# Masking the first layer's attention probabilities on GpSimd instead of adding mask products to its scores

## The chip, the core and the metric

The kernel runs on one core of a Trainium2 chip. Its engines work side by side, each in the order of its own queue, and wait for one another on semaphores: TensorE (PE in the profile; PEld is its weight load), VectorE (DVE), ScalarE (ACT), GpSimd (POOL) and SyncE (SP), which issues most transfers. The metric is the time of one execution on the device in microseconds (us), as the median of several runs; lower is better.

## The reference

Two transformer layers over 2048 positions of 256 features. Each layer is attention and a mixture of experts, each behind a layer norm and added to the residual. The change is in the first layer's attention, 16 heads of 16 features:

```python
scores = jnp.einsum('bhtd,bhsd->bhts', q, k) * scale
neg = jnp.finfo(scores.dtype).min
causal = jnp.triu(jnp.full((Tn, Tn), neg, dtype=scores.dtype), k=1)
probs = jax.nn.softmax(scores + causal, axis=-1)
y = jnp.einsum('bhts,bhsd->bhtd', probs, v)
```

So a position sees itself and earlier positions alone: probabilities of later keys are zero. The second layer's attention has the same mask and a linear position bias.

## The kernel before

**Attention of a layer.** The 16 heads go in four groups of four, the 2048 queries in four blocks of 512 (`NB`), the keys in tiles of 128. Two passes run interleaved. The first pass finds each query's largest score: `step_mm` multiplies queries by keys (line 807) and adds the mask in the diagonal tile by a product with `tri` (line 811); `step_max` reduces on VectorE (line 1086). After a block's last step comes a "row" step: the maxima are transposed on TensorE (line 788), copied by VectorE (line 1097), split by GpSimd into three bf16 parts (`split_max`, lines 569 to 577) and written by three DMAs from GpSimd's queue (line 581) into extra rows of `q_stack`. So the second pass's products give scores with the maximum already taken off.

The second pass goes by units: `UNITS` lists (block b, key tile j, width w) with j from 0 to 4b + 3, 40 units a group, 160 a layer, counted here 0 to 159. In a unit `scores` computes the four heads' scores for w queries, two heads (a half) at a time (line 823), keys in the partitions and queries in the free dimension. The last four tiles of a block, j >= 4b, are the diagonal units, with w = 512, 384, 256 and 128; there each head's first 128 columns get a mask product, `tri` times the bf16 identity, onto the same PSUM bank (line 827). ScalarE takes the exponential of each half (line 673) into one of four slots of `probs`. `values` multiplies the probabilities with `v_all` (line 839), which also holds a column of ones for the sums. After a block's last unit `output` on VectorE transposes and divides (lines 1103 to 1114) and GpSimd stores the block by a DMA (`store_y`, line 588).

**What sets the order.** `schedule()` plans TensorE's queue ahead of time from rough costs: for unit k it puts the scores of unit k + 1, both halves, then the values of unit k, and fills in steps of the first pass where they are ready. TensorE walks this list, `SCHEDULE`. `side_order()` keeps its steps and puts each block's output behind the next step; VectorE, GpSimd and SyncE walk that shorter list, `SIDE_ORDER`. GpSimd takes of it the row steps and the stores. Right behind row 3 it also adds the output bias to the residual in four instructions (`add_row`, line 551). Rows and outputs are counted 0 to 15 in a layer, four a group.

**Waits.** `scores` of unit k + 1 wait for the exponential of the same half of unit k (`at_exp`), since they write the same banks; `values` of unit k wait for both exponentials of unit k; the exponential of unit k waits for the values of unit k - 2 (`at_pv`), which read its slots. A unit with j = 0 waits for its block's maxima rows (`a_row`).

Of the kernel before, what the change touches and what calls it, by code (L numbers as in the profile page):

```python
# [22 lines left out]
ALU = mybir.AluOpType  # L23
# [3 lines left out]
P = 128  # L27
# [6 lines left out]
TPB = TB // P  # L34
# [66 lines left out]
UNITS = pass_b_units()  # L101
NU = len(UNITS)
A_BLOCKS = pass_a_items()

A_STEPS = [s for b in range(NB) for s in [("max", it) for it in A_BLOCKS[b]] + [("row", b)]]
# [93 lines left out]
def side_order():  # L199


    order, waiting = [], None
    for event in SCHEDULE:
        if event[0] == "values":
            if waiting is not None:
                order.append(waiting)
                waiting = None
            k = event[1]
            b, j, _ = UNITS[k % NU]
            if j == TPB * (b + 1) - 1:  # L210
                waiting = ("output", k // NU * NB + b)
        elif event[0] == "step":
            order.append(event)
            if waiting is not None:
                order.append(waiting)
                waiting = None
    order.append(waiting)
    return order
# [33 lines left out]
def two_layers(nc, x, attn_w0, attn_w1, columns, rows, gate_up0, down0, merge0, dominant0,  # L252
               w1, w2, b2, sw1, sw2, place_q, place_k, ones, expert_of_row, out):
    with ExitStack() as ctx:
# [3 lines left out]
        def sem(name):  # L258
            return ctx.enter_context(nc.semaphore(name))

        def sems(name, n):
            return [sem(f"{name}{i}") for i in range(n)]
# [103 lines left out]
        at_place = sems("at_place", 2)  # L366
        at_score = sems("at_score", 2)
        at_exp = sems("at_exp", 2)
        at_pv = sems("at_pv", 2)
        at_ofree = sems("at_ofree", 2)  # L370
        at_dve = sems("at_dve", 2)
# [37 lines left out]
        def _(sp):  # L409
# [78 lines left out]
            for l in range(2):  # L488
                if l == 1:
                    load_places(0)  # L490
                for b in range(NB):
                    for n in range(4):
                        store_parts(l, b, n)
                        if n == 2:
                            for slot in range(2):
                                sp.wait_ge(pj_out[l][slot], 32 * (b + 1))
                            load_parts(0, b, b + 1, at_first[l][b])
                    if l == 0 and b == 1:
                        load_small()
                for slot in range(2, 4):  # L500
                    sp.wait_ge(pj_out[l][slot], 32 * NB)
                load_stack(l, 1)
                for what, n in SIDE_ORDER:
                    if what == "output":
                        if n % NB == NB - 1 and n // NB + 2 < NG:
                            sp.wait_ge(at_yn[l], n + 1)
                            load_stack(l, n // NB + 2)
                        elif l == 0 and n == NBLK - 1:
                            sp.wait_ge(at_yn[l], NBLK)
                    elif A_STEPS[n % NA][0] == "row":  # L510
                        blk = n // NA * NB + A_STEPS[n % NA][1]
                        if blk == 2:
                            sp.wait_ge(a_split[l], 3)
                            if l == 1:
                                sp.wait_ge(down_mm[0], NT // 2)
                            load_mix(l)
                if l == 0:
                    sp.wait_ge(acc_mm[0], NT // 2)
                    for n in range(4):
                        load_attn(1, n)  # L520
# [8 lines left out]
        def _(pool):  # L529
# [30 lines left out]
            def split_max(l, n):  # L560
# [18 lines left out]
                for r in range(3):  # L579
                    dst = q_stack[R_MAX[l] + r:R_MAX[l] + r + 1, n // NA % 2, b, :, :].rearrange("a h c -> a (h c)")  # L580
                    pool.dma_start(dst, mrow[:, s, r, :]).then_inc(a_row[l][s], 16)

            def store_y(l, blk):

                grp, b = blk // NB, blk % NB
                r0 = 64 * (grp % 2)
                pool.wait_ge(at_yn[l], blk + 1)
                pool.dma_start(yT[r0:r0 + 64, grp // 2, b * TB:(b + 1) * TB], y_n[0:P:2, b % 2, :]).then_inc(at_y[l][b % 2], 16)  # L588

            for l in range(2):  # L590
                for b in range(NB):
                    low_parts(l, b)
                    for n in range(PJ_ITEMS):
                        for step in early_steps(b, n):
                            if A_STEPS[step][0] == "row":
                                split_max(l, step)
                for what, n in SIDE_ORDER:
                    if what == "output":
                        store_y(l, n)
                    elif A_STEPS[n % NA][0] == "row" and n >= EARLY:  # L600
                        split_max(l, n)
                        if n // NA == 0 and A_STEPS[n][1] == NB - 1:
                            for b in range(NB):
                                add_row(l, 2 * l + 1, b, ln_xn[2 * l], TPB * (b + 1))
                if l == 1:
                    for b in range(NB):
                        add_row(2, 4, b, ln_xn[3], TPB * (b + 1))
# [119 lines left out]
        def _(pe):  # L727
# [86 lines left out]
            def scores(l, k, hh):  # L814

                grp, (b, j, w) = k // NU, UNITS[k % NU]
                if j == 0 and hh == 0:
                    pe.wait_ge(a_row[l][b % 2], 48 * (grp * 2 + b // 2 + 1))
                if k:
                    pe.wait_ge(at_exp[l], 2 * (k - 1) + hh + 1)  # L820
                for h in (2 * hh, 2 * hh + 1):
                    diag = j >= TPB * b
                    last = pe.matmul(psum[:, h, 0:w], k_stack[0:KB[l], grp % 2, j // TPB, h, j % TPB * P:(j % TPB + 1) * P],  # L823
                                     q_stack[0:KB[l], grp % 2, b, h, TB - w:TB],
                                     start=True, stop=not diag)
                    if diag:
                        last = pe.matmul(psum[:, h, 0:P], tri[:, :], ident_bf[:, :], start=False, stop=True)  # L827
                last.then_inc(at_score[l], 1)

            def values(l, k):  # L830

                grp, (b, j, w) = k // NU, UNITS[k % NU]
                blk = grp * NB + b
                if j == 0:
                    if blk:
                        pe.wait_ge(at_ofree[l], blk)
                pe.wait_ge(at_exp[l], 2 * k + 2)
                for h in range(G):
                    last = pe.matmul(psum[32 * h:32 * h + HD + 1, O_BANK, TB - w:TB], v_all[:, j, G * grp + h, :],  # L839
                                     probs[:, (2 * k + h // 2) % 4, h % 2, 0:w], start=(j == 0), stop=(j == TPB * (b + 1) - 1),  # L840
                                     skip_group_check=True)
                last.then_inc(at_pv[l], 1)
# [170 lines left out]
        def _(dve):  # L1013
# [235 lines left out]
            for l in range(2):  # L1249
                if l == 0:  # L1250
                    layer_norm(0, 0)
                    layer_norm(0, 1)
                    first_constants()
                    for b in range(2):
                        project(0, b)
                        layer_norm(0, b + 2)
                else:
                    layer_norm(2, NB - 1)
                project(l, 2)
                project(l, NB - 1)  # L1260
                for what, n in SIDE_ORDER:
                    if what == "step":
                        if n >= EARLY:
                            step_max(l, n)
                        continue
                    if n == NBLK - 1:

                        for pair in range(EARLY_OUTS):
                            add_acc(l, "out", pair)
                        layer_norm(2 * l + 1, 0)  # L1270
                    output(l, n)
                    if l == 0 and n == NBLK - NB:
                        later_constants()
                route = (route0, route1)[l]
                route(0)
                for b in range(NB):
                    if b + 1 < NB:
                        layer_norm(2 * l + 1, b + 1)
                    mixture(l, b)
                    if b == 0:  # L1280
                        add_acc(l, "out", EARLY_OUTS)
                        add_acc(l, "out", EARLY_OUTS + 1)
                    if b + 1 < NB:
                        route(b + 1)
                    if l == 0 and b:
                        layer_norm(2, b - 1)
                    add_acc(l, "down", 2 * b)
                    add_acc(l, "down", 2 * b + 1)
                    if l == 0 and b >= 2:
                        project(1, b - 2)  # L1290
# [95 lines left out]
```

## Time and profile before

| | |
|---|---|
| median of 3 runs | 1457.73 us (1456.95 to 1463.03) |
| the profiled execution | 1459.7 us |
| its span, first to last instruction | 1457.8 us |
| mean granted clock of TensorE | 0.956 |
| TensorE, VectorE, ScalarE, GpSimd busy | 94%, 66%, 47%, 14% of the span |

A row of the timeline gives the start in us from the span's start, the duration in us, the engine, the line of the kernel, the operation, what it writes and reads, how many instructions the row holds, and in brackets the idle time of the engine before it with what ended that. Rows of a table by stretch give for each engine its busy time and the number of its instructions, in the order TensorE, weight loads, VectorE, ScalarE, GpSimd, then TensorE's granted clock (1.00 is 2.4 GHz, 0.50 is 1.2 GHz), the DMA share and GB/s. The two layers' attention runs from about 77 to 546 us and from 777 to 1243 us.

### The profile page before, as it was taken

To read this page: it belongs to the slowest core of one execution; us is meant where nothing else is said; L and a number is where in the kernel's file an instruction comes from. 1 tells how busy PE (TensorE), PEld (TensorE's weight loads), DVE (VectorE), ACT (ScalarE), POOL (GpSimd) and SP (SyncE) were. 2 spreads that over 40 slices of the span, in tenths; PEclk is the share of its full clock that TensorE was granted. 3 is DMA by queue.
4 is the path that set the end of the run, shared out by engine and by line. 5 is a ranking of instruction groups with operands and counts; after the bars stand their busy time and mean duration, and the time that the engine had idled before them with its cause. 6 is when DMAs were issued, how large, how long until landed. Compare 5 with 4: busy or idle time off the path is not lost.

```text
span 1457.8 us, 20051 instructions
## 1 busy us (share of the span) xinstructions
PE 1363.5 (94%) x7816; PEld 615.4 (42%) x7816; DVE 967.9 (66%) x1985; ACT 685.1 (47%) x856; POOL 202.2 (14%) x345
## 2 busy tenths in 40 slices
PE   6869999999999998999997899999999999899998
PEld 3423334333333244656553333333333334375565
DVE  5668889888898515454358788988888861423321
ACT  3324465666666762223132355666666676313211
POOL 2311231211211100001032104112112110100000
PEclk9978999999999998999998899999999999899999
DMA  5582105205100000100147510450440000000000
GB/s 173 150 128 51 30 5 66 34 5 75 25 5 9 9 1 4 42 1 16 50 116 135 92 33 6 50 62 5 54 58 5 8 5 4 4 4 11 15 15 15
DMA packets 40345, 57.50 MB, mean 39 GB/s; under 512 B 12608, under 2 KB 31304, under 8 KB 40136
## 3 DMA queue, kind: packets, MB, share of 16 engines
q1 hardware_dynamic: 35642, 51.62, 19.8%
q0 software_dynamic: 4608, 4.60, 1.5%
q8 instruction: 62, 1.02, 0.3%
q14 instruction: 33, 0.27, 0.1%
HBM read 36.92 MB, written 14.68 MB: 35 GB/s over the span
## 4 chain that ended last, share of the span: by engine, by line
PE 83%; DVE 10%; DMA 3%; ACT 2%; issue 1%; POOL 1%; SPq 0%; DVEq 0%; ACTq 0%
PE psum L839 18%; PE psum L807 16%; PE psum L823 15%; PE psum L935 9%; PE psum L913 6%; DVE mx L1086 5%; PE psum L921 5%; PE psum L765 3%; PE psum L858 2%; DMA q_stack<-area 2%; PE psum L827 2%; PE psum L811 2%; PE psum L773 2%; PE psum L871 1%; PE psum L741 1%; DVE area L1103 1%
## 5 line engine op out<-in xcount | busy, mean ns | idle before, releaser
L1086 DVE TENSOR_REDUCE mx<-psum 128x1 f32<-128x512 f32 (+3 forms) x1120 | 679.8, 666 | 78.8 <-PE psum L811 40.5
L673 ACT ACTIVATE work<-psum 128x1024 f32<-128x1024 f32 (+3 forms) x640 | 541.8, 893 | 398.3 <-PE psum L823 259.5
L807 PE MATMUL psum<-k_stack,q_stack 108*128 108x512 bf16 (+7 forms) x1280 | 391.1, 361 | 13.3 <-DVE mx L1086 11.7
L823 PE MATMUL psum<-q_stack,k_stack 99*128 99x512 bf16 (+7 forms) x1280 | 348.7, 354 | 21.1 <-DMA q_stack<-area 19.5
L839 PE MATMUL psum<-work,v_all 128*17 128x512 f32 (+3 forms) x2560 | 297.2, 537 | 6.6 <-DVE area L1103 6.1
L807 PEld LDWEIGHTS psum<-k_stack,q_stack 96*128 96x128 bf16 (+1 forms) x1280 | 115.8, 99 | 295.9 <-DVE mx L1086 234.7
L823 PEld LDWEIGHTS psum<-q_stack,k_stack 99*128 99x128 bf16 (+1 forms) x1280 | 118.6, 99 | 166.8 <-ACT work L673 60.9
L935 PE MATMUL psum<-w_mix,work 128*128 128x256 f32 x512 | 125.8, 406 | 0.9 <-DVE work L1229 0.9
L1125 DVE TENSOR_TENSOR xs<-psum,xs 128x512 f32<-128x512 f32 x32 | 22.1, 691 | 136.6 <-PE psum L935 88.3
L935 PEld LDWEIGHTS psum<-w_mix,work 128*128 128x128 f32 x512 | 102.9, 204 | 22.0 <-issue 5.8
L811 PE MATMUL psum<-tri,ident_bf 128*128 128x128 bf16 x512 | 102.3, 226 | 0.0
L1229 DVE TENSOR_TENSOR work<-psum,work 128x512 f32<-128x512 f32 x56 | 38.7, 692 | 92.2 <-PE psum L900 91.9
L827 PE MATMUL psum<-ident_bf,tri 128*128 128x128 bf16 x512 | 99.1, 219 | 0.0
L913 PE MATMUL psum<-xT,w_mix 128*128 128x512 f32 x192 | 88.5, 607 | 1.2 <-DVE work L1220 1.2
L839 PEld LDWEIGHTS psum<-work,v_all 128*17 128x17 f32 x2560 | 42.5, 95 | 100.5 <-issue 57.9
L921 PE MATMUL psum<-xT,w_mix 128*128 128x512 f32 x160 | 81.8, 640 | 0.0
L569 POOL TENSOR_TENSOR area<-area,zeros 16x128 bf16<-16x128 f32 x32 | 14.2, 444 | 438.5 <-DVE area L1097 438.5
L558 POOL TENSOR_TENSOR work<-qk_r,work 128x512 bf16<-128x512 f32 x32 | 36.6, 1157 | 238.5 <-ACT work L640 238.5
L588 POOL DMA_DIRECT2D xT<-area x32 | 17.9, 559 | 359.0 <-DVE area L1114 358.8
L765 PE MATMUL psum<-xT,w_attn 128*128 128x512 f32 x128 | 62.8, 628 | 0.7 <-ACT xT L619 0.7
L811 PEld LDWEIGHTS psum<-tri,ident_bf 128*128 128x128 bf16 x512 | 51.9, 101 | 17.0 <-issue 4.8
L827 PEld LDWEIGHTS psum<-ident_bf,tri 128*128 128x128 bf16 x512 | 50.2, 98 | 10.5
(114 smaller groups left out, 867.4 us busy)
## 6 DMA issues: line engine op xcount, KB each, us to landing
q_stack<-q_parts SPq DMA_DIRECT2D x36, 256.0 KB, 16.0
k_stack<-k_parts SPq DMA_DIRECT2D x36, 256.0 KB, 18.0
q_parts<-work SPq DMA_DIRECT2D x32, 192.0 KB, 2.7
k_parts<-work SPq DMA_DIRECT2D x32, 192.0 KB, 2.7
xT<-area POOLq DMA_DIRECT2D x32, 128.0 KB, 2.5
q_stack<-q_parts SPq DMA_DIRECT2D x48, 64.0 KB, 2.8
k_stack<-k_parts SPq DMA_DIRECT2D x48, 64.0 KB, 2.8
xs<-x SPq DMA_DIRECT2D x4, 512.0 KB, 7.4
```

Of the source, the lines that this page charges most:

```text
L673: act.activation(probs[:, (2 * k + hh) % 4, :, 0:w], psum[:, 2 * hh:2 * hh + 2, 0:w], ACT.Exp).then_inc(at_exp[l], 1)
L765: last = pe.matmul(psum[:, bank, :], w_attn[:, which, k, m * P:(m + 1) * P], xT[:, k, b * TB:(b + 1) * TB], start=(k == 0), stop=(k == KD ...
L807: last = pe.matmul(dst, q_stack[0:KA[l], par, i // TPB, h0 + h, i % TPB * P:(i % TPB + 1) * P], k_stack[0:KA[l], par, s0 // TB, h0 + h, s0 ...
L811: last = pe.matmul(dst[:, w - P:w], ident_bf[:, :], tri[:, :], start=False, stop=True)
L823: last = pe.matmul(psum[:, h, 0:w], k_stack[0:KB[l], grp % 2, j // TPB, h, j % TPB * P:(j % TPB + 1) * P], q_stack[0:KB[l], grp % 2, b, h, ...
L827: last = pe.matmul(psum[:, h, 0:P], tri[:, :], ident_bf[:, :], start=False, stop=True)
L839: last = pe.matmul(psum[32 * h:32 * h + HD + 1, O_BANK, TB - w:TB], v_all[:, j, G * grp + h, :], probs[:, (2 * k + h // 2) % 4, h % 2, 0:w ...
L913: last = pe.matmul(psum[:, HID_BANKS[2 * (n % 2) + s], :], w[:, k, m * P:(m + 1) * P], xb(k), start=(k == 0), stop=(k == KD - 1))
L921: last = pe.matmul(psum[:, HID_BANKS[n % 4], :], w, xb(k), start=(k == 0), stop=(k == KD - 1))
L935: last = pe.matmul(dst, hidden[:, m, c0:c0 + P], w[:, m, :], start=(m == 0 and l == 0), stop=(m == mm - 1))
L1086: V.tensor_reduce(mx[:, h0:h0 + nh, i, s0 // TB], slot[:, 0:nh * w].rearrange("p (h c) -> p h c", h=nh), AX.X, ALU.max).then_inc(a_max[l], 1)
L1229: V.tensor_tensor(hidden[:, m, :], psum[:, SIDE_BANK, :], src[:, q % 2, :], ALU.mult).then_inc(hid_done[l], 1)
```

## The change

In layer 0 the second pass's diagonal units lose their mask products; layer 1 keeps them, and the first pass keeps its own in both layers. Instead GpSimd runs `affine_select` over the first 128 columns of each head's probabilities, behind the exponential: where the key's number in the tile (the partition) exceeds the query's (the column) it writes zero. One instruction handles a half (two heads, 128 x 2 x 128, f32, in place). A diagonal unit's `values` now also wait for both of its selects (`at_select`). `side_order()` puts a unit's select at the place of the unit's second half of scores; VectorE and SyncE skip these entries, and so does GpSimd in layer 1.

```diff
@@ side_order
+        elif event[0] == "scores" and event[2] == 1 and UNITS[event[1] % NU][1] >= TPB * UNITS[event[1] % NU][0]:
+            order.append(("select", event[1]))
         elif event[0] == "step":
             order.append(event)
...
+            def select(k):
+
+                for hh in range(2):
+                    pool.wait_ge(at_exp[0], 2 * k + hh + 1)
+                    p = probs[:, (2 * k + hh) % 4, :, 0:P]
+                    pool.affine_select(out=p, in_=p, compare_op=ALU.is_ge, fill=0.0, base=0,
+                                       pattern=[[0, 2], [1, P]], channel_multiplier=-1).then_inc(at_select, 1)
...
                 for what, n in SIDE_ORDER:
                     if what == "output":
                         store_y(l, n)
+                    elif what == "select":
+                        if l == 0:
+                            select(n)
...
                 for h in (2 * hh, 2 * hh + 1):
-                    diag = j >= TPB * b
+                    diag = l == 1 and j >= TPB * b
...
+                if l == 0 and j >= TPB * b:
+                    pe.wait_ge(at_select, 2 * (TPB * blk + j - TPB * b + 1))
                 pe.wait_ge(at_exp[l], 2 * k + 2)
```

How the queues stand where group 0 ends and group 1 begins. GpSimd's queue before, from the last write of row 5's maxima: row 6's split and writes, then outputs 3, 4 and 5 (what an instruction waits for stands in brackets).

```order
L581 DMA q_stack<-area 1x16x128 x2
L569 TENSOR_TENSOR area<-area,zeros 16x128 [waits a_row0_0,a_max0]
L571 TENSOR_TENSOR area<-area 16x128 [waits a_cut0]
L573 TENSOR_TENSOR area<-area,zeros 16x128 [waits a_cut0]
L575 TENSOR_TENSOR area<-area 16x128 [waits a_cut0]
L577 TENSOR_TENSOR area<-area,zeros 16x128 [waits a_cut0]
L581 DMA q_stack<-area 1x16x128 [waits a_split0]
L581 DMA q_stack<-area 1x16x128 x2
L588 DMA xT<-area 64x512 [waits at_yn0] x3
```

The same piece after the change: the selects of units 36 to 40 (two each) come first, then row 6, output 3, and then the selects of units 41 to 43.

```order
L591 AFFINE_SELECT work<-work 128x2x128 [waits at_exp0] x10
L572 TENSOR_TENSOR area<-area,zeros 16x128 [waits a_row0_0,a_max0]
L574 TENSOR_TENSOR area<-area 16x128 [waits a_cut0]
L576 TENSOR_TENSOR area<-area,zeros 16x128 [waits a_cut0]
L578 TENSOR_TENSOR area<-area 16x128 [waits a_cut0]
L580 TENSOR_TENSOR area<-area,zeros 16x128 [waits a_cut0]
L584 DMA q_stack<-area 1x16x128 [waits a_split0]
L584 DMA q_stack<-area 1x16x128 x2
L599 DMA xT<-area 64x512 [waits at_yn0]
L591 AFFINE_SELECT work<-work 128x2x128 [waits at_exp0] x6
```

So unit 41's selects stand behind a row's split and a store. TensorE's queue before, from the second half of unit 42's scores to the values of unit 41 and the steps behind them:

```order
L823 MATMUL psum<-q_stack,k_stack 128x256 [waits at_exp0]
L827 MATMUL psum<-ident_bf,tri 128x128
L823 MATMUL psum<-q_stack,k_stack 128x256
L827 MATMUL psum<-ident_bf,tri 128x128
L807 MATMUL psum<-k_stack,q_stack 128x512 [waits a_max0]
L839 MATMUL psum<-work,v_all 17x384 [waits at_exp0]
L839 MATMUL psum<-work,v_all 17x384 x3
L807 MATMUL psum<-k_stack,q_stack 128x512 [waits a_max0] x2
```

And after the change:

```order
L837 MATMUL psum<-q_stack,k_stack 128x256 [waits at_exp0]
L837 MATMUL psum<-q_stack,k_stack 128x256
L821 MATMUL psum<-k_stack,q_stack 128x512 [waits a_max0]
L855 MATMUL psum<-work,v_all 17x384 [waits at_exp0,at_select]
L855 MATMUL psum<-work,v_all 17x384 x3
L821 MATMUL psum<-k_stack,q_stack 128x512 [waits a_max0] x2
```

The two mask products are gone, the values wait for one semaphore more, and the order is otherwise as it was.

## Rows read from the trace of the kernel before

**Rows 1.** The page's first part: busy us, share of the span, instructions.
```profile
PE 1363.5 (94%) x7816; PEld 615.4 (42%) x7816; DVE 967.9 (66%) x1985; ACT 685.1 (47%) x856; POOL 202.2 (14%) x345
```

**Rows 2.** Busy times by stretch: most of layer 0's attention.
```profile
137.00:504.00 367.00, 361.03 (x2538) 132.62 (x2538) 315.58 (x547) 224.22 (x264) 64.14 (x121) 0.98 0.19 29
```

**Rows 3.** Mask products: the page's group; first and last in unit 39's scores, timeline.
```profile
L827 PE MATMUL psum<-ident_bf,tri 128*128 128x128 bf16 x512 | 99.1, 219 | 0.0
...
227.69 0.22 PE L823 MATMUL psum<-q_stack,k_stack 99*128 99x128 bf16 x1
...
228.10 0.22 PE L827 MATMUL psum<-ident_bf,tri 128*128 128x128 bf16 x1
```

**Rows 4.** Timeline, TensorE: block 1's first scores, behind units 0 to 3.
```profile
105.77 0.61 PE L823 MATMUL psum<-q_stack,k_stack 99*128 99x512 bf16 x1 [9.81 <-DMA q_stack<-area]
```

**Rows 5.** Timeline, ScalarE and TensorE: exponentials and values of unit 158.
```profile
543.60 1.09 ACT L673 ACTIVATE work<-psum 128x512 f32<-128x512 f32 x2 [0.36 <-PE psum L827]
...
545.17 1.00 PE L839 MATMUL psum<-work,v_all 128*17 128x256 f32 x16
```

**Rows 6.** Groups by line and shape, GpSimd, start of the kernel.
```profile
L534 POOL TENSOR_SCALAR_AFFINE_SELECT ident<-ident 128x128 f32<-128x128 f32 x1 | 0.3, 289 | 0.2 <-POOL zeros L532 0.2
```

**Rows 7.** Timeline, GpSimd and TensorE: row 6, output 3, values of unit 41.
```profile
232.33 0.45 POOL L569 TENSOR_TENSOR area<-area,zeros 16x128 bf16<-16x128 f32 x1 [24.68 <-DVE area L1097]
232.86 0.42 POOL L571 TENSOR_TENSOR area<-area 16x128 f32<-16x128 f32 x1
...
236.71 0.57 POOL L588 DMA_DIRECT2D xT<-area  x1
...
234.91 0.84 PE L839 MATMUL psum<-work,v_all 128*17 128x384 f32 x8
```

**Rows 8.** Timeline, ScalarE and TensorE: exponentials and values of unit 36.
```profile
219.81 1.94 ACT L673 ACTIVATE work<-psum 128x1024 f32<-128x1024 f32 x2 [1.26 <-PE psum L827]
...
223.78 0.62 PE L839 MATMUL psum<-work,v_all 128*17 128x512 f32 x4
```

**Rows 9.** Timeline, GpSimd and TensorE: end of row 8, values of unit 62.
```profile
290.39 1.48 POOL L581 DMA_DIRECT2D q_stack<-area  x3 [0.29 <-POOL area L577]
...
290.71 0.63 PE L839 MATMUL psum<-work,v_all 128*17 128x256 f32 x8
```

**Rows 10.** Timeline: unit 80's exponentials, row 10, output 7, values of unit 81.
```profile
338.12 1.94 ACT L673 ACTIVATE work<-psum 128x1024 f32<-128x1024 f32 x2 [0.79 <-PE psum L827]
...
339.15 0.45 POOL L569 TENSOR_TENSOR area<-area,zeros 16x128 bf16<-16x128 f32 x1 [25.64 <-DVE area L1097]
...
343.40 0.57 POOL L588 DMA_DIRECT2D xT<-area  x1
...
343.33 0.84 PE L839 MATMUL psum<-work,v_all 128*17 128x384 f32 x8
```

**Rows 11.** Timeline, GpSimd and TensorE: bias additions, values of unit 23.
```profile
177.05 9.25 POOL L551 TENSOR_TENSOR xs<-xs,brow 128x1024 f32<-128x1024 f32 x4
...
185.48 0.63 PE L839 MATMUL psum<-work,v_all 128*17 128x128 f32 x8
```

**Rows 12.** Three stands of TensorE (timeline), and four stretches with the granted clock.
```profile
748.48 0.34 PE L807 MATMUL psum<-k_stack,q_stack 108*128 108x384 bf16 x1 [1.86 <-DVE mx L1086]
...
39.82 1.12 PE L741 MATMUL psum<-ident,area 128*128 128x128 f32 x4 [3.03 <-ACT xT L619]
...
50.06 0.34 PE L807 MATMUL psum<-k_stack,q_stack 96*128 96x384 bf16 x1 [1.86 <-DVE mx L1086]
...
749.00:753.00 4.00, 4.00 (x9) 1.59 (x8) 2.02 (x5) 1.00 (x2) 0.72 (x1) 0.57 0.78 198
...
39.00:43.00 4.00, 3.18 (x11) 2.78 (x12) 0.21 (x1) 1.36 (x3) 1.69 (x2) 0.57 0.72 195
...
51.00:58.00 7.00, 7.00 (x36) 4.31 (x35) 5.66 (x11) 3.52 (x6) 3.69 (x4) 1.00 0.46 114
...
179.00:186.00 7.00, 6.23 (x27) 2.24 (x27) 5.09 (x10) 1.86 (x2) 7.00 (x4) 0.51 0.00 0
```

**Rows 13.** The page's group of the first pass's products.
```profile
L807 PE MATMUL psum<-k_stack,q_stack 108*128 108x512 bf16 (+7 forms) x1280 | 391.1, 361 | 13.3 <-DVE mx L1086 11.7
```

More of the change, by code:

```diff
@@ L368, in two_layers @@
         at_exp = sems("at_exp", 2)
+        at_select = sem("at_select")
         at_pv = sems("at_pv", 2)
@@ L509, in _ @@
                             sp.wait_ge(at_yn[l], NBLK)
-                    elif A_STEPS[n % NA][0] == "row":
+                    elif what == "step" and A_STEPS[n % NA][0] == "row":
                         blk = n // NA * NB + A_STEPS[n % NA][1]
@@ L1261, in _ @@
                 for what, n in SIDE_ORDER:
+                    if what == "select":
+                        continue
                     if what == "step":
```

## The prediction
> **What bounds the kernel now.** I read the engines' busy shares first, then the busy times by stretch, then the rows of single instructions in layer 0's attention. TensorE is busy 94% of the span; GpSimd only 14% [rows 1]. In the stretch that holds most of layer 0's attention, 137 to 504 us, TensorE is busy 361.0 of 367.0 us at a granted clock of 0.98, VectorE 315.6, ScalarE 224.2 and GpSimd 64.1 [rows 2]. So TensorE is the bound there: what is taken off its queue shortens the span, and what makes its queue stand lengthens it, nearly one for one. The reader should see that GpSimd's 17% is an average; what matters is what stands in its queue when a select is wanted.
>
> **What is removed: 256 mask products, 14.8 us of TensorE.** Layer 0 has 64 diagonal units (16 in each of four groups) with four mask products each, half of the 512 of line 827. The group's mean of 219 ns [rows 3] is the length of one with its pipeline, not its price. In the unit with 128 columns, score products and mask products have the same size and alternate: from the first start, 227.69, to the last, 228.10, are seven steps in 0.41 us [rows 3], so one costs 0.058 us. 256 x 0.058 = 14.8 us.
>
> Not all of it arrives. Units 0 to 3 stand ahead of the 9.81 us wait for the row maxima's transfer [rows 4], which I expect to end when it does now: 16 x 0.058 = 0.9 us lost. Units 140 to 143 and 156 to 159 have no maximum steps between them: the exponentials of unit 158 end at 543.60 + 1.09 = 544.69 and its values start at 545.17, 0.48 us later [rows 5]; the select needs more than that (below), so there the wait replaces the 32 masks' 1.9 us. At each of the six places below, some six masks stand between the point that starts GpSimd's work and the waiting values: 36 x 0.058 = 2.1 us more of waiting, not of gain. Left are 14.8 - 0.9 - 1.9 - 2.1 = 9.9 us.
>
> **What is added: 128 selects on GpSimd.** The trace has one of 128 x 128 in 289 ns [rows 6]. The new one has 256 elements in a partition; it lies between 0.29 us (all fixed cost) and 0.58 us (twice). I take 0.43, the middle, since no row decides between the ends. The Trainium skill ("GPSIMD Engine Reference", 3.1 Elementwise) gives about 1.03 cycles an element at 1.2 GHz for simple bodies; worked out from it, an estimate, 128 more elements are 0.11 us, a select 0.40, and the sum below 0.4 us smaller; no row shows this size. GpSimd takes 0.08 us between the end of one instruction and the next that waits for it (232.33 + 0.45 to 232.86 in [rows 7]); for the hand-over to TensorE I estimate twice that, 0.15.
>
> Where GpSimd is free, the second select ends about 0.08 + 0.43 + 0.15 = 0.66 us after the exponential. The usual diagonal unit has that time: unit 36's exponentials end at 219.81 + 1.94 = 221.75, its values start at 223.78, 2.0 us later [rows 8]; score products and maximum steps cover the wait. Costed at nothing, but about ten units with 256 columns have only some 1.2 us less the removed masks; at 0.58 us a select they would begin to wait.
>
> **The wait that is added.** GpSimd works in order, and the selects are put at their unit's place in the planner's order, behind whatever stands there. At six units that is long work. The values wait in TensorE's queue, so behind them wait all further score products and maximum steps, and VectorE and ScalarE run dry. For each: the end of the work ahead, plus two selects and the hand-over (0.86 + 0.15 = 1.01), minus the start of the values now.
> Unit 41: row 6's split and the store of output 3 come first; the store ends at 236.71 + 0.57 = 237.28 [rows 7], the selects 238.29; values now at 234.91: **3.4 us**. (Unit 40's selects ahead of row 6 are not counted.)
> Unit 62: row 8 ends at 290.39 + 1.48 = 291.87, selects 292.88; values at 290.71: **2.2** [rows 9]. Unit 102 repeats it: 2.2.
> Unit 81: row 10 must now also follow unit 80's selects: exponentials end at 338.12 + 1.94 = 340.06, selects 340.57, against a start of row 10 at 339.15, so 1.4 later; the store ends at 343.40 + 0.57 + 1.4 = 345.4, selects 346.4; values at 343.33: **3.1** [rows 10]. Unit 121 repeats it: 3.1.
> Unit 23: behind row 3 stand the four additions of the output bias, until 177.05 + 9.25 = 186.30; selects 187.31; values at 185.48: **1.8** [rows 11].
> Sum 3.4 + 2.2 + 2.2 + 3.1 + 3.1 + 1.8 = 15.8 us. In each of the six the units behind do not wait again, since their selects are done while the values ahead run.
> The rows themselves start at most 1.4 us later and serve blocks that begin tens of us on; nothing is late for that. GpSimd's DMAs are as many as before. In layer 1 nothing changes.
>
> **The clock after a stand.** A stand of TensorE has a second price. After it stood 1.86 us (to 748.48) and 3.03 us (to 39.82), the granted clock was 0.57 in the next 4 us; after 1.86 us to 50.06 it stayed at 1.00 [rows 12]. The levels are 1.2 and 2.4 GHz: 0.57 over 4 us is (1 - 0.57) x 4 = 1.7 us of work lost; in 179 to 186 the clock was 0.51, (1 - 0.51) x 7 = 3.4 us lost [rows 12]. I take 1.7 for each of six stands: 10.2 us. Bounds: 0 and 6 x 3.4 = 20.4.
> The Trainium skill ("TensorE: Matmul & The Clock Gate", Part 1) says that half rate is the default and that activity releases it; by that rule, which speaks against the change, every stand risks a fall, and without it the sum would stop at 5.9; two of the three stands named bear it out.
>
> **Sum.** 15.8 - 9.9 = 5.9 us, with the clock 16.1 us. On the profiled execution (1459.7 us, span 1457.8) that is 1475.8; on the median of 1457.73, 1473.8. I predict 1474.
>
> **Rivals.**
> (a) Stalls without the clock: the six stands happen, the clock stays, as after 50.06. 1457.7 + 5.9 = 1463.6, within 0.5% (7.3 us, about what a measurement of this kernel can tell from no change).
> (b) Not slower: the stands are given back. Place: the maximum steps behind the six values. Today TensorE waits 11.7 us for VectorE in front of line 807, about half of it, 5.9 us, in layer 0 [rows 13]; a stand lets VectorE drain, so these waits could vanish. If also all 14.8 us arrive and the clock stays: 1457.7 + 15.8 - 14.8 - 5.9 = 1452.8. It decides from where the six stands together cost less than the masks' gain, 9.9 / 6 = 1.65 us each; for over 0.5% faster they must sum to under 2.6 us. Against it: TensorE hardly waits there, and GpSimd's order is fixed.
> (c) Stands as good as absent, because the work ahead of the selects runs earlier than I place it: 1457.7 - 14.8 = 1443. Against it: the order shows that row and store come first.
> (d) The select is long: at 0.58 us the six cost 12 x 0.15 = 1.8 more, some ten further units wait 0.1 to 0.3 us each (2), and the clock falls for 3.4 us' worth: 1457.7 + 5.9 + 3.8 + 20.4 = 1488.
> That the change does not do what it says is excluded by the order: the masks of layer 0 are gone from TensorE's queue and 128 selects stand in GpSimd's.
>
> **How the numbers follow.** Forecast 0.60 (slower); (a) 0.18, whose time lies around the half per cent, so 0.13 within and 0.05 slower; (b) 0.11, 0.09 within and 0.02 faster; (c) 0.05 faster; (d) 0.06 slower. Faster 0.07, within 0.22, slower 0.71. The range takes in (a) from below and most of (d): 1460 to 1487; left out are (b), (c), the lower edge of (a) and the far end of (d), under 2 in 10.
>
> **What would show it.** Line 827 falls to 256 instructions, TensorE's busy time by about 15 us less what a slower clock adds. The values' line shows six stands of some 2 to 4 us that GpSimd's select ended, at units 23, 41, 62, 81, 102 and 121, and the clock falls behind them. The new select's mean is 0.3 to 0.6 us. Wrong would be the forecast if the stands are shorter than 1.7 us, if they are many short ones elsewhere (then the select or its hand-over is longer than I take), or if the clock stays up through them.

## The result, and the profile after

The changed kernel takes 1474.26 us in the median (1468.17 to 1477.35, five runs), the kernel before, five runs too, 1460.30: a ratio of 1.0095, 95% interval 1.0075 to 1.0115. That is 13.9 us slower, with 11 to 17 in the interval. Forecast were 16.1 us and a time of 1474. That the time is hit to 0.3 us is luck: the kernel before is 2.6 us above the median of 1457.73 that the forecast stood on, and the change came out 2.2 us smaller.

The profiled execution took 1477.35 us (span 1475.6), 17.7 us more than the one profiled before; it is the slowest of the five, and why they differ is a point below. The page's first part and the two groups that the change touches, columns as in [rows 1] and [rows 3]:

```profile
PE 1362.8 (92%) x7560; PEld 600.7 (41%) x7560; DVE 967.8 (66%) x1985; ACT 685.1 (46%) x856; POOL 253.4 (17%) x473
...
L855 PE MATMUL psum<-work,v_all 128*17 128x512 f32 (+3 forms) x2560 | 300.4, 542 | 25.2 <-POOL work L591 18.0
...
L591 POOL TENSOR_SCALAR_AFFINE_SELECT work<-work 128x256 f32<-128x256 f32 x128 | 50.8, 408 | 189.9 <-ACT work L687 188.8
```

TensorE has 256 instructions fewer, and yet its busy time stays at 1362.8 us against 1363.5: 14.8 us of products are gone, and (1 - clock) x span, the time lost against the full clock, rose from 64.1 to 78.2 us in these two executions. The values' group (line 855, before it was 839) now has idle time that a select on GpSimd ended, 18.0 us of it. The stretch of [rows 2] again:

```profile
137.00:504.00 367.00, 343.55 (x2218) 116.38 (x2217) 308.13 (x534) 211.38 (x248) 98.57 (x209) 0.95 0.20 28
```

TensorE, packed before (361.0 of 367.0), now lies idle for 23 us of it, and its granted clock fell from 0.98 to 0.95. Where it lies idle is in its timeline: these are all the waits over 1.9 us that a select ended.

```profile
186.81 0.61 PE L855 MATMUL psum<-work,v_all 128*17 128x128 f32 x5 [1.97 <-POOL work L591]
...
239.96 0.84 PE L855 MATMUL psum<-work,v_all 128*17 128x384 f32 x8 [3.47 <-POOL work L591]
...
297.84 0.41 PE L855 MATMUL psum<-work,v_all 128*17 128x256 f32 x4 [2.48 <-POOL work L591]
...
353.91 0.79 PE L855 MATMUL psum<-work,v_all 128*17 128x384 f32 x4 [3.20 <-POOL work L591]
...
411.44 0.63 PE L855 MATMUL psum<-work,v_all 128*17 128x256 f32 x8 [2.48 <-POOL work L591]
...
467.62 0.84 PE L855 MATMUL psum<-work,v_all 128*17 128x384 f32 x4 [3.21 <-POOL work L591]
```

They are the values of units 23, 41, 62, 81, 102 and 121, the six named. What TensorE waits for at unit 41 is in GpSimd's timeline, which answers to [rows 7]:

```profile
233.84 0.41 POOL L591 TENSOR_SCALAR_AFFINE_SELECT work<-work 128x256 f32<-128x256 f32 x1 [0.51 <-ACT work L687]
234.21 0.45 POOL L572 TENSOR_TENSOR area<-area,zeros 16x128 bf16<-16x128 f32 x1
...
237.07 1.49 POOL L584 DMA_DIRECT2D q_stack<-area  x3 [0.30 <-POOL area L580]
238.55 0.57 POOL L599 DMA_DIRECT2D xT<-area  x1
239.13 1.48 POOL L591 TENSOR_SCALAR_AFFINE_SELECT work<-work 128x256 f32<-128x256 f32 x4
```

The last select of unit 40 ends at 234.25; then come row 6's split, its three DMAs and the store of output 3, 4.9 us together; only at 239.13 do unit 41's selects start, and 0.05 us after the second of them, which ends at 239.91, TensorE goes on, at 239.96. Unit 42's selects follow at once: four in 1.48 us.

The clock behind the stands, by stretch (columns as in [rows 2], the granted clock is the third number from the end):

```profile
240.00:246.00 6.00, 6.00 (x39) 1.81 (x40) 3.69 (x6) 2.20 (x4) 1.39 (x4) 0.72 1.06 114
299.00:303.00 4.00, 4.00 (x24) 1.67 (x22) 2.51 (x4) 2.17 (x3) 0.00 (x0) 0.57 0.00 0
354.00:358.00 4.00, 4.00 (x24) 1.06 (x25) 1.33 (x2) 0.77 (x2) 1.39 (x4) 0.57 1.04 113
412.00:416.00 4.00, 4.00 (x24) 1.60 (x21) 2.19 (x4) 2.05 (x2) 0.10 (x1) 0.57 0.00 0
466.00:474.00 8.00, 6.38 (x30) 1.88 (x30) 2.68 (x4) 1.85 (x4) 3.08 (x8) 0.57 0.06 19
```

Behind each of these five the clock was at its lower level, 1.2 GHz, for a part of the stretch; behind unit 23 it was so before already ([rows 12], 179 to 186) and stayed so for longer.

**A ledger by the start of the values.** The two programs queue the same values in the same order, so the start of a unit's values after less that before says how far behind the changed kernel is there. The starts are those of lines 855 and 839 in the two timelines.

| unit | start before | start after | behind by | since the row above |
|---|---|---|---|---|
| 0 | 80.58 | 81.05 | 0.47 | (differs from execution to execution) |
| 22 | 173.33 | 172.93 | -0.40 | masks gone |
| 23 | 185.48 | 186.81 | 1.33 | stand, 1.7 |
| 24 | 187.84 | 190.47 | 2.64 | clock, 1.3 (but see the first experiment) |
| 34 | 217.63 | 220.28 | 2.65 | no diagonal units: 0.0 |
| 40 | 232.92 | 234.67 | 1.75 | masks gone |
| 41 | 234.91 | 239.96 | 5.05 | stand, 3.3 |
| 44 | 241.22 | 247.61 | 6.38 | clock, 1.3 |
| 61 | 288.48 | 293.29 | 4.82 | masks gone |
| 62 | 290.71 | 297.84 | 7.13 | stand, 2.3 |
| 64 | 295.93 | 304.62 | 8.69 | clock, 1.6 |
| 74 | 326.01 | 334.70 | 8.69 | no diagonal units: 0.0 |
| 159 | 545.76 | 563.94 | 18.19 | two further pairs of such stands |

A diagonal unit that does not stand brings 0.24 us, four times 0.058. Over layer 0 the six stands add 15.7 us (1.73, 3.30, 2.31, 3.03, 2.31, 3.04), the units right behind them, where the clock is low, 9.7 (1.3 at unit 24, 8.4 behind the other five), the removed masks take 10.1 off, and small waits add 2.9: 0.47 ahead of unit 0 and 1.29 at units 3 to 13, where other executions differ too, 0.16 at unit 40, and 1.01 at units 140, 142 and 159, where a select is waited for. From there to the end nothing of this size changes: layer 1's first values are 17.64 us behind, its last 17.83.

### The profile page after: what moved, and what is told of

It is laid out like the page before. It is cut to its first block, busy times and chain, and to the rows that moved or that the text cites. A ratio compares the mean times of both kernels' runs of the same rounds, so it can differ in the third digit from the quotient of the medians.

```text
span 1475.6 us, 19729 instructions
## 1 busy us (share of the span) xinstructions
PE 1362.8 (92%) x7560; PEld 600.7 (41%) x7560; DVE 967.8 (66%) x1985; ACT 685.1 (46%) x856; POOL 253.4 (17%) x473
## 4 chain that ended last, share of the span: by engine, by line
PE 79%; DVE 10%; POOL 4%; DMA 3%; ACT 2%; issue 1%; SPq 0%; DVEq 0%; POOLq 0%; ACTq 0%
PE psum L855 17%; PE psum L821 15%; PE psum L837 14%; PE psum L951 8%; PE psum L929 6%; DVE mx L1102 5%; PE psum L937 5%; PE psum L779 3%; PE psum L874 2%; DMA q_stack<-area 2%; PE psum L825 2%; PE psum L787 2%; ACT work L687 1%; PE psum L887 1%; PE psum L755 1%
## 5 line engine op out<-in xcount | busy, mean ns | idle before, releaser
L821 PE MATMUL psum<-k_stack,q_stack 108*128 108x512 bf16 (+7 forms) x1280 | 396.5, 365 | 12.6 <-DVE mx L1102 11.0
L837 PE MATMUL psum<-q_stack,k_stack 99*128 99x512 bf16 (+7 forms) x1280 | 343.9, 358 | 21.6 <-DMA q_stack<-area 19.8
L855 PE MATMUL psum<-work,v_all 128*17 128x512 f32 (+3 forms) x2560 | 300.4, 542 | 25.2 <-POOL work L591 18.0
L591 POOL TENSOR_SCALAR_AFFINE_SELECT work<-work 128x256 f32<-128x256 f32 x128 | 50.8, 408 | 189.9 <-ACT work L687 188.8
L929 PEld LDWEIGHTS psum<-xT,w_mix 128*128 128x128 f32 x192 | 36.9, 195 | 42.2 <-issue 41.7
```

Source lines behind the costliest of these rows:

```text
L591: pool.affine_select(out=p, in_=p, compare_op=ALU.is_ge, fill=0.0, base=0, pattern=[[0, 2], [1, P]], channel_multiplier=-1).then_inc(at_se ...
L821: last = pe.matmul(dst, q_stack[0:KA[l], par, i // TPB, h0 + h, i % TPB * P:(i % TPB + 1) * P], k_stack[0:KA[l], par, s0 // TB, h0 + h, s0 ...
L929: last = pe.matmul(psum[:, HID_BANKS[2 * (n % 2) + s], :], w[:, k, m * P:(m + 1) * P], xb(k), start=(k == 0), stop=(k == KD - 1))
```

## The experiments

Theory: the loss is what stands ahead of six selects in GpSimd's queue, and the clock that falls behind these stands. Rivals: the select costs the values time wherever it stands; another engine becomes the bound when TensorE has less to do, so that the masks were worth little; TensorE's stands are given back; the clock is no part of it.

**Selects first in GpSimd's queue.** The same instructions and waits; within a run of diagonal units the row splits and stores that stood between selects go behind them.

```diff
+def pool_order():
+    order, held, last = [], [], None
+    for what, n in SIDE_ORDER:
+        if what == "select":
+            order.append((what, n))
+            last = n
+            if ("select", n + 1) not in SIDE_ORDER:
+                order += held
+                held = []
+        elif what == "step" and A_STEPS[n % NA][0] != "row":
+            continue
+        elif last is not None and ("select", last + 1) in SIDE_ORDER and not (what == "step" and n == NA - 1):
+            held.append((what, n))
+        else:
+            order.append((what, n))
+    assert not held
+    return order
...
-                for what, n in SIDE_ORDER:
+                for what, n in POOL_ORDER:
...
+                        if n == BIAS_AFTER:
                             for b in range(NB):
                                 add_row(l, 2 * l + 1, b, ln_xn[2 * l], TPB * (b + 1))
```

> The changed kernel with another order in GpSimd's queue alone: within a run of diagonal units the selects go first and the row splits and stores that stood between them go behind (unit 23's selects go between row 3 and the bias additions). Same instructions, same waits of the values. Theory (the loss is what stands ahead of six selects in GpSimd's queue, and the clock behind these stands): all six stands go, and with them their share of the clock; the masks' gain is left, 14.8 less 0.9 (units 0 to 3) and 1.9 (the eight units without steps) = 12.0 us: 1457.7 - 12.0 = 1446, a ratio of 0.992 to the kernel before. Rival (a select costs the values time wherever it stands, through its own duration and two hand-overs): the time stays near 1474, ratio 1.01.

Measured: 1450.83 us (1446.85 to 1455.31), a ratio of 0.9929 to the kernel before, interval 0.9901 to 0.9957: 10.4 us faster, 12.0 expected, and the fastest complete version here. GpSimd and TensorE around unit 41:

```profile
232.23 0.41 POOL L615 TENSOR_SCALAR_AFFINE_SELECT work<-work 128x256 f32<-128x256 f32 x1 [0.30 <-ACT work L711]
233.05 0.41 POOL L615 TENSOR_SCALAR_AFFINE_SELECT work<-work 128x256 f32<-128x256 f32 x1 [0.41 <-ACT work L711]
...
236.82 0.44 POOL L596 TENSOR_TENSOR area<-area,zeros 16x128 bf16<-16x128 f32 x1
...
241.06 0.57 POOL L623 DMA_DIRECT2D xT<-area  x1
...
234.11 0.84 PE L879 MATMUL psum<-work,v_all 128*17 128x384 f32 x8
```

Unit 41's selects are done at 233.46, row 6 waits until 236.82, and nobody waits for row 6 or the store. The values at 234.11 have no wait in brackets. In the whole kernel TensorE's idle time in front of the values that a select ended is 4.6 us, against 40.5 in the changed kernel. These answers for the values' line count weight loads and products; of the products alone it is 1.2 against 18.0.

```profile
  POOL work L615: 4.6, 11
```

```profile
  POOL work L591: 40.5, 23
```

So the select is not dear in itself; its place was.

One place shows something else. These are the stretches around unit 23's values: the kernel before, the changed kernel, and two stretches of this kernel.

```profile
186.00:190.00 4.00, 4.00 (x30) 1.65 (x26) 3.70 (x8) 2.66 (x4) 3.39 (x8) 1.00 0.01 2
...
186.00:190.00 4.00, 3.19 (x15) 1.14 (x16) 1.92 (x4) 1.02 (x1) 3.39 (x9) 0.50 0.00 0
...
179.00:186.00 7.00, 7.00 (x30) 2.54 (x29) 5.42 (x9) 2.34 (x3) 7.00 (x4) 0.50 0.01 2
186.00:190.00 4.00, 4.00 (x19) 1.16 (x18) 2.74 (x6) 1.96 (x3) 3.40 (x8) 0.64 0.01 3
```

With the selects first TensorE does not stand in front of unit 23's values (it is busy for 7.00 of 7.00 us), and still the clock stays at its lower level into the second stretch; units 24 and 25 lose 2.2 us. So the 1.3 us at unit 24 in the changed kernel cannot be put down to the stand with any certainty.

**No mask in layer 0's second pass.** The selects and their wait are left out of the changed kernel, so it leaves out the causal mask in layer 0's probabilities; it shows what the products were worth.

```diff
                     elif what == "select":
-                        if l == 0:
-                            select(n)
+                        pass
...
-                if l == 0 and j >= TPB * b:
-                    pe.wait_ge(at_select, 2 * (TPB * blk + j - TPB * b + 1))
```

> The mask products of layer 0's second pass are gone and nothing takes their place: no selects, no wait for them. The computation leaves out the causal mask in layer 0's probabilities, so the kernel shows what the products alone were worth. Theory (a mask product costs 0.058 us of TensorE's queue, and TensorE is the bound): 14.8 less 0.9 for units 0 to 3: 1443.8, ratio 0.990; 0.24 us off at each diagonal unit's values. Rival (VectorE's maxima or ScalarE's exponentials take over as the bound when TensorE gets faster): less than half of it, 1452 or more, ratio 0.996 or more.

Measured: 1445.29 us, ratio 0.9902 (0.9882 to 0.9922), 14.3 us faster (to within 3), with 13.9 expected. So 0.058 us a product, read from starts, holds as the price and the group's mean of 219 ns (56 us for 256) does not, and no other engine takes over.

**Masks and selects.** The changed kernel with the mask products kept.

```diff
-                    diag = l == 1 and j >= TPB * b
+                    diag = j >= TPB * b
```

> Selects and their waits as in the changed kernel, but layer 0 keeps its mask products too. It shows what the selects alone cost. Theory: the six stands of 15.8 us together, about 1 us in the eight units without steps, and a fall of the clock behind each of the six, 10 us: 1457.7 + 27 = 1485, ratio 1.018. If gain and cost add up, its difference to the kernel before less the gain of the kernel without masks is the change's own difference within 4 us (some masks' gain lies ahead of the stands). Rival (the stands are given back when TensorE has the masks to run meanwhile): ratio under 1.010.

Measured: 1478.16 us, ratio 1.0135 (1.0106 to 1.0163), 19.7 us slower; 27 were expected, a miss. In its trace the stands are near what was expected: 14.8 us by the same ledger, for 15.8. The clock is not: it fell behind the stands of 2.85, 1.92 and 2.85 us at units 81, 102 and 121, but not behind those of 3.27 and 1.93 us at units 41 and 62, and the units behind all six lost 7.1 us, not 10:

```profile
241.14 0.84 PE L855 MATMUL psum<-work,v_all 128*17 128x384 f32 x8 [3.27 <-POOL work L591]
...
241.00:247.00 6.00, 5.86 (x49) 2.24 (x49) 4.66 (x8) 3.08 (x5) 1.56 (x5) 1.00 1.06 117
...
354.00:359.00 5.00, 4.51 (x29) 1.71 (x30) 1.91 (x3) 0.77 (x2) 1.96 (x6) 0.66 1.05 119
...
413.00:418.00 5.00, 4.51 (x28) 1.53 (x29) 1.97 (x3) 1.83 (x2) 1.14 (x4) 0.66 0.01 1
```

Gain and cost alone do not add up to the change either: 19.7 - 14.3 = 5.4 us against 13.9. Part of the 8.5 between is the masks' gain lost in front of stands and in the last eight units (4.0 by the prediction's count), part the clock (9.7 less 7.1 in the two traces); the rest, 1.9, is within what the three intervals allow. Stands are not given back: by the ledger this kernel is 6.23 us behind at unit 41 and 6.23 still at unit 60.

**TensorE at work through the stands.** The changed kernel; the last half of scores ahead of each of the six values is computed several times over, to the same result.

```diff
+FILL = {24: 4, 42: 13, 63: 18, 82: 12, 103: 18, 122: 12}
...
-                for h in (2 * hh, 2 * hh + 1):
+                filled = FILL.get(k, 0) if l == 0 and hh == 1 else 0
+                for h in [2 * hh, 2 * hh + 1] * (filled + 1):
```

> The changed kernel with TensorE kept at work through the six stands: the second half of the scores of units 24, 42, 63, 82, 103 and 122, which are queued just ahead of the six waiting values, is computed 5, 14, 19, 13, 19 and 13 times, to the same result. Theory (the clock falls because TensorE stands; it costs about 9.7 us of the 16): the six values start when they did (GpSimd's queue is the same), the granted clock stays at 1.00 behind them, and the time falls by 8 to 10 us against the changed kernel: 1465, ratio about 1.004. Rival (the clock falls for another reason, or its fall costs nothing since other engines are waited for): the time stays near 1474, ratio 1.01.

Measured: 1467.09 us (1464.07 to 1469.42), ratio 1.0055 (1.0035 to 1.0075). By the ratios that is 5.8 us faster than the changed kernel (to within 4), against 8 to 10 expected; the two profiled executions are 13.3 us apart. TensorE's timeline at unit 41, and the stretches that answer to the five above:

```profile
233.67 3.45 PE L839 MATMUL psum<-q_stack,k_stack 99*128 99x256 bf16 x30
...
237.98 0.84 PE L857 MATMUL psum<-work,v_all 128*17 128x384 f32 x8 [0.64 <-POOL work L592]
...
238.00:244.00 6.00, 5.96 (x45) 1.97 (x45) 4.89 (x9) 3.48 (x5) 1.40 (x4) 1.00 1.07 115
294.00:298.00 4.00, 3.62 (x33) 1.71 (x34) 2.59 (x4) 2.38 (x4) 1.04 (x3) 1.00 0.01 1
349.00:353.00 4.00, 4.00 (x38) 1.42 (x36) 2.86 (x5) 1.86 (x4) 1.33 (x4) 1.00 1.07 117
405.00:409.00 4.00, 4.00 (x36) 1.85 (x29) 2.88 (x5) 2.57 (x3) 0.52 (x2) 1.00 0.00 0
459.00:467.00 8.00, 7.33 (x61) 2.73 (x62) 6.26 (x11) 5.13 (x7) 1.80 (x5) 1.00 0.04 16
```

Thirty products instead of four fill most of the stand, and the values still wait for GpSimd: by the ledger they lose 3.30 us at unit 41 and 2.31, 3.04, 2.31 and 3.03 at the next four, to 0.01 us what they lost in the changed kernel (unit 23's lose 2.33 against 1.73). But the clock stays at 1.00 behind all five, and the losses right behind the stands are gone. So in these two executions the fall of the clock goes with TensorE's standing idle, and its price is apart from the wait's. One trace of each does not tell how often it falls: the runs' mean granted clocks, 0.953 to 0.957 here and 0.947 to 0.955 in the changed kernel, overlap.

**Every select twice, selects first.** The fast version above, with each select repeated in place.

```diff
                 for hh in range(2):
                     pool.wait_ge(at_exp[0], 2 * k + hh + 1)
                     p = probs[:, (2 * k + hh) % 4, :, 0:P]
+                    again[0] += 1
+                    pool.affine_select(out=p, in_=p, compare_op=ALU.is_ge, fill=0.0, base=0,
+                                       pattern=[[0, 2], [1, P]], channel_multiplier=-1).then_inc(at_again, 1)
+                    pool.wait_ge(at_again, again[0])
                     pool.affine_select(out=p, in_=p, compare_op=ALU.is_ge, fill=0.0, base=0,
                                        pattern=[[0, 2], [1, P]], channel_multiplier=-1).then_inc(at_select, 1)
```

> The kernel with the selects first in GpSimd's queue, but every select done twice in a row (the second changes nothing), so that a half costs GpSimd about 0.41 + 0.07 + 0.41 = 0.89 us instead of 0.41. It asks how much of the select's latency the work between exponential and values hides, and what it costs when that cover is gone. In the kernel with the selects first the values of units with 256 columns start 0.56 to 1.25 us after their second exponential; with the longer select they cannot start before 1.41 (the two halves now queue up behind each other on GpSimd). Theory (a wait costs what it exceeds its cover by, one for one): the 14 units of 256 columns outside the steps' end wait 0.2 to 0.85 us longer each, 7 us together, the units of 512, 384 and 128 columns about 1 us together, the eight units at the end 4 to 5 us: 12 us on 1450.8, 1463, ratio 1.002, and no fall of the clock, since no single stand is over 1 us. Rival (the other queues take up such short waits): under 5 us, 1455 or less, ratio 0.997 or less.

Measured: 1458.82 us, ratio 0.9996 (0.9983 to 1.0008), some 9.8 us over the single select by the ratios; 12 were expected. By the ledger the units of 256 columns add 6.1 us (7 expected), the last eight units 3.7 (4 to 5), the units of 512 and 384 columns 0.7. At unit 78, with the single select first and the double one behind it:

```profile
333.34 0.63 PE L879 MATMUL psum<-work,v_all 128*17 128x256 f32 x8
```

```profile
333.83 0.62 PE L886 MATMUL psum<-work,v_all 128*17 128x256 f32 x8 [0.60 <-POOL work L622]
```

The cover is real and has an end: 0.44 us more in a select by itself, 0.48 where they follow each other, ate the whole gain of the masks.

## Why the prediction was right, point by point

**The masks.** 0.058 us each: the kernel without masks bears it out, 14.3 us (to within 3) against 13.9. What arrives in the changed kernel was put at 9.9 us, with the waits of the last eight units set off against their masks; the ledger has 10.1, less 1.0 for those waits.

**The select's cost.** Taken at 0.43 us from bounds of 0.29 and 0.58, it is 0.408, and two in a row take 0.77, not 0.86. The estimate of 0.40 worked out from the Trainium skill ("GPSIMD Engine Reference", 3.1 Elementwise) came nearer than the middle of the bounds. The hand-over to TensorE was put too high: it is 0.05 us, not 0.15.

**The cover.** Right: of the 64 diagonal units 54 don't wait; outside the six places only units 140, 142, 158 and 159 do (0.45, 0.19, 0.19 and 0.38 us), all among the eight for which the prediction expected it. Unit 140's selects stand behind row 15, a seventh such place, which the prediction did not list.

**The stands.** 15.7 us for 15.8 forecast, each place within 0.15 us, and the rival that they are given back fell: the ledger stands still behind each. That is somewhat better than the step deserved: at unit 41 the selects of unit 40 ahead of row 6 were left out (row 6 starts 1.88 us later than before where the values ahead are 1.75 behind, so 0.13), and selects and hand-over were put too long by 0.2 us a place.

**The clock.** Right in kind, and in the price of one fall: behind the five stands units lost 1.3, 1.6, 1.3, 1.7 and 2.5 us, 1.7 in the mean, as forecast. (One of the two rows it came from was read a little high: the stretch from 39 to 43 in [rows 12] begins 0.8 us before its stand ends at 39.82, so part of its 1.7 is idle time.) Too many were the six falls, taken as certain. The profiled execution shows five, and 9.7 us with unit 24's; by the ratios the filled kernel gives 5.8 us back (to within 4), some three falls, by an estimate at 1.7 each. The five runs show why one execution doesn't settle it. Their mean granted clocks run from 0.947 (span 1475.6) to 0.955 (span 1466.5). (1 - clock) x span is 78.2 us in the first and 66.0 in the second, 64.1 in the kernel before. That is not a price, since it counts idle time at the lower level too: it differs by 12.2 us where the spans differ by 9.1. But the spread goes with the clock. The Trainium skill ("TensorE: Matmul & The Clock Gate", Part 1) has it that the array's default is half rate and that activity releases it; the filled kernel agrees, where TensorE at work keeps 1.00 through the same waits.

**The sum.** 16.1 us were forecast and 13.9 measured, with 11 to 17 in the interval, so the two do not differ for certain. Without the clock the forecast was 5.9 us; the ledger has 15.7 - 10.1 + 2.9 = 8.5, and the filled kernel is 8.0 us slower than the kernel before (to within 3). So the clock at the median was some 4 to 5 us less than forecast, and small waits of 2.9 us, of which the forecast had priced the last eight units' alone, made up part of it: two misses against each other, and to that extent the sum is nearer than its terms.

What stays open: which stands the clock falls behind, and how often. It fell behind all five in the one trace and behind three of five in the kernel with both masks; around unit 23 it was low with the stand and without.

## What to carry to other kernels

Before work is moved to an engine that is mostly idle, look at what its queue holds at the moments when the result is wanted: 17% busy was harmless in 54 of 64 places and cost under 0.5 us each in four, and in the other six a row split of 4.3 us, a store or four additions stood ahead. The cure cost nothing but order, and turned 0.95% slower into 0.7% faster. A stand of the bounding engine can cost more than its length where its clock falls behind it; and a matmul's price is the distance of starts, not its listed duration.

## What the runs showed of the hardware that was not expected

GpSimd's `affine_select` over 128 x 256 f32 takes 408 ns where 128 x 128 takes 289 [rows 6]: 0.12 us for the second 128 elements. By an estimate from these two, one select over a whole unit's four heads would take 0.65 us, against 0.77 for two in a row; no run has it. The hand-overs are short: GpSimd starts 0.07 us after an exponential's end (233.05 - 232.98 at unit 41 with selects first) and TensorE 0.05 us after a select's. And a stand of 3.3 us between dense work left TensorE's clock at 1.00 in one trace, while one of 1.9 us in the same trace brought it to 0.66 over the next 5 us.
